# Edge streams of a graph network: PE addresses in runs, one-hots on ScalarE, compares with a PSUM bank

## What was changed

Three things are edited in `stream`, and `prepare` makes other constants for them.

1. `hot` is made by ScalarE instead of VectorE, at the end of its step: Square of (rank - pid) into `off`, then Relu of (1 - off). For whole numbers that is 1 where they are equal, else 0. The first two groups are made ahead of the loop.
2. `ahot` has the tile as its outer index, and is made by eight compares a group, each of 256 elements: a PSUM bank `psI` that holds 0 to 255, with the tile's column of `rel` (now f32) as the scalar of each partition.
3. TensorE's addresses are worked out through byte views (`bitcast(U8)`), for two tiles at once, with `lower_ap` two tiles ahead of their use in `expand`, and for four tiles ahead of the wait on `zeroed` in `collect`, where the three parts share an address.

`psX` and `psY` become one bank, which makes room for `psI`. The transposes that open a chunk's work now wait for `alphad`.

```diff
-            rel=sb("rel", [P, TILES], BF16),
+            rel=sb("rel", [P, TILES]),
-            rankX=sb("rankX", [P, 2 * P, GROUP], BF16),
-            pid=sb("pid", [P, 2]),
+            iota=sb("iota", [P, 2 * P]),
+            pidN=sb("pidN", [P, 2]), one=sb("one", [P, 1]),
...
-        ahot = [sb(f"ahot{s}", [P, 2 * P, GROUP], BF16) for s in range(2)]
+        off = sb("off", [P, 2, GE], BF16)
+        ahot = [sb(f"ahot{s}", [P, GROUP, 2 * P], BF16) for s in range(2)]
...
-        psX, psY = ps("psX"), ps("psY")
+        psX, psI = ps("psX"), ps("psI")
...
+                def onehot(it, s):
+                    g = it * RING + s
+                    a.wait_ge(fed[s % 4], it * (3 * FEED) + (s // 4) * FEED + FEED)
+                    wait(a, made, g - 1)
+                    wait(a, hots, g)
+                    for x in range(2):
+                        a.activation(off[:, x, :], rank[s % 4][:, :], ACT.Square, bias=m["pidN"][:, x:x + 1]).then_inc(apart, 1)
+                    for x in range(2):
+                        a.wait_ge(apart, g * 2 + (x + 1))
+                        last = a.activation(hot[s % 2][:, x, :], off[:, x, :], ACT.Relu, bias=m["one"][:, 0:1], scale=-1.0)
+                    last.then_inc(hots, 1)
...
+                    if within(u + 2, GROUPS):
+                        if known(u):
+                            onehot((u + 2) // RING, (u + 2) % RING)
+                        else:
+                            onehot(it if s + 2 < RING else it + 1, (s + 2) % RING)
...
+                v.tensor_copy(psI[:, 0:2 * P], m["iota"][:, :]).then_inc(xch, 1)
...
-                def onehot(it, s):
-                    g = it * RING + s
-                    v.wait_ge(fed[s % 4], it * (3 * FEED) + (s // 4) * FEED + FEED)
-                    wait(v, made, g - 1)
-                    for a in range(2):
-                        last = v.tensor_scalar(hot[s % 2][:, a, :], rank[s % 4][:, :], m["pid"][:, a:a + 1], None, ALU.is_equal)
-                    last.then_inc(hots, 1)
...
                 def collect_hot(k, ks):
                     wait(v, summed, k * 2 - 2)
-                    v.tensor_tensor(ahot[ks % 2][:, :, :], over(m["rel"][:, bass.ds(k * GROUP, GROUP)], 1, [P, 2 * P, GROUP]),
-                                    m["rankX"][:, :, :], ALU.is_equal).then_inc(ahots, 1)
+                    for j in range(GROUP):
+                        last = v.tensor_scalar(ahot[ks % 2][:, j, :], psI[:, 0:2 * P], m["rel"][:, bass.ds(k * GROUP + j, 1)], None, ALU.is_equal)
+                    last.then_inc(ahots, 1)
...
+                dstB = dstW[:, :, :, :].rearrange("p t w f -> p (t w f)").bitcast(U8)
+                sumB = [psA[h][:, :].bitcast(U8) for h in range(2)]
+                def dst_rows(some):
+                    at = [[[dstB[:, bass.ds(w * (2 * dc) + (part * WINS + a) * (2 * dc), 2 * dc)].bitcast(BF16) for part in range(3)]
+                           for a in range(2)] for w in some]
+                    for one in at:
+                        for a in range(2):
+                            for part in range(3):
+                                pe.lower_ap(one[a][part])
+                    return at
+                def sum_rows(h, w):
+                    at = [sumB[h][:, bass.ds(w * (4 * CW) + a * (4 * CW), 4 * CW)].bitcast(F32) for a in range(2)]
+                    for a in range(2):
+                        pe.lower_ap(at[a])
+                    return at
...
+                    at = dst_rows(windows[0:2])
                     for j in range(GROUP):
-                        w = windows[j]
+                        if j % 2 == 0 and j + 2 < GROUP:
+                            at += dst_rows(windows[j + 2:j + 4])
...
-                                last = pe.matmul(o, hot[s % 2][:, a, j * P:(j + 1) * P], dstAt[a][part][:, bass.ds(w, 1), :],
+                                last = pe.matmul(o, hot[s % 2][:, a, j * P:(j + 1) * P], at[j][a][part],
...
+                        at = [sum_rows(h, windows[FL * h + j]) for j in range(FL)]
                         pe.wait_ge(zeroed, k * 2 + (h + 1))
...
-                                    last = pe.matmul(sums[h][a][:, bass.ds(w, 1), :], ahot[ks % 2][:, a * P:(a + 1) * P, j],
+                                    last = pe.matmul(at[j - FL * h][a], ahot[ks % 2][:, j, a * P:(a + 1) * P],
```

More of the change, by code:

```diff
@@ L18 @@
 BF16 = mybir.dt.bfloat16
+U8 = mybir.dt.uint8
 I32 = mybir.dt.int32
@@ L265, in prepare @@
         LOADS = 10
-        MADE = 22
+        MADE = 23
         with nc.Block() as block:
@@ L328, in _ @@
                        allow_small_or_imprecise_dtypes=True).then_inc(made, 1)
-                g.iota(m["pid"][:, :], pattern=[[P, 2]], base=0, channel_multiplier=1,
+                g.memset(m["one"][:, :], 1.0).then_inc(made, 1)
+                g.iota(m["pidN"][:, :], pattern=[[-P, 2]], base=0, channel_multiplier=-1,
                        allow_small_or_imprecise_dtypes=True).then_inc(made, 1)
@@ L848, in stream @@
         masked = [sem(f"masked{s}") for s in range(3)]
-        hots, made, took, scored, sch, xch, ready, blank, wl, pch, sub, past = (
-            sem(n) for n in ("hots", "made", "took", "scored", "sch", "xch", "ready", "blank", "wl", "pch", "sub", "past"))
+        hots, made, took, scored, sch, xch, ready, blank, wl, pch, sub, past, apart = (
+            sem(n) for n in ("hots", "made", "took", "scored", "sch", "xch", "ready", "blank", "wl", "pch", "sub", "past", "apart"))
         turned, ended, gaveE, carried, gaveC, lowered, exped, backed, alphad = (
@@ L931, in step @@
                         a.wait_ge(backed, xc + 1)
-                        a.activation(alpha[xs][:, :, :].rearrange("p h t -> p (h t)"), psY[:, 384:384 + R], ACT.Copy).then_inc(alphad, 1)
+                        a.activation(alpha[xs][:, :, :].rearrange("p h t -> p (h t)"), psX[:, 256:256 + R], ACT.Copy).then_inc(alphad, 1)
                     if within(k, GROUPS):
@@ L943, in step @@
                         a.wait_ge(backed, xc + 1)
-                        a.activation(alpha[xs][:, 0, :], psY[:, 384:384 + CT], ACT.Copy).then_inc(alphad, 1)
+                        a.activation(alpha[xs][:, 0, :], psX[:, 256:256 + CT], ACT.Copy).then_inc(alphad, 1)
+                    if within(u + 2, GROUPS):
[3 more added lines that the diff above has]
+                            onehot(it if s + 2 < RING else it + 1, (s + 2) % RING)
+                onehot(0, 0)
+                onehot(0, 1)
                 rounds(a, step, END)
@@ L955, in _ @@
                     v.memset(tk1[:, :, :], 0.0).then_inc(xch, 1)
-                FIRST = 3 if i == 3 else 2
+                FIRST = 4 if i == 3 else 3
                 v.wait_ge(xch, FIRST)
@@ L993, in neighbours @@
                     return take.rearrange("a (x n) -> a x n", x=2)[:, :, 0:R - 1]
-                given = psY[0:1, 0:2 * (P + 1)].rearrange("a (x n) -> a x n", x=2)[:, :, 0:R - 1]
+                given = psX[0:1, P:P + 2 * (P + 1)].rearrange("a (x n) -> a x n", x=2)[:, :, 0:R - 1]
                 def highest(xc, xs, xq):
@@ L1017, in highest_all @@
                     v.wait_ge(gaveC, xc + 1)
-                    v.tensor_copy(carry[:, :], psY[0:R, 258:260]).then_inc(sub, 1)
+                    v.tensor_copy(carry[:, :], psX[0:R, 400:402]).then_inc(sub, 1)
                     v.wait_ge(sub, (xc + 1) * (2 if i == 3 else 1) - (1 if i == 3 else 0))
@@ L1118, in step @@
                         flush(k - 2, (ks - 2) % RING)
[L1119 to L1123, removed]
                     if within(k - 1, GROUPS):
@@ L1147, in step @@
                         score(it, s)
-                onehot(0, 0)
-                onehot(0, 1)
                 rounds(v, step, END)
@@ L1195, in give_ends @@
                     pe.sem_inc(past, 1)
-                    pe.transpose(psY[0:1, 0:R], ends[:, 1:2], m["ident"][0:R, 0:R])
-                    pe.transpose(psY[0:1, P:P + R], ends[:, 0:1], m["ident"][0:R, 0:R]).then_inc(sem_out, 1)
+                    pe.transpose(psX[0:1, P:P + R], ends[:, 1:2], m["ident"][0:R, 0:R])
+                    pe.transpose(psX[0:1, 2 * P:2 * P + R], ends[:, 0:1], m["ident"][0:R, 0:R]).then_inc(sem_out, 1)
                 def give_carry(sem_in, value, sem_out):
@@ L1202, in give_carry @@
                     for x in range(2):
-                        last = pe.transpose(psY[0:R, 258 + x:259 + x], car[0:1, x, 0:R], m["ident"][0:1, 0:1])
+                        last = pe.transpose(psX[0:R, 400 + x:401 + x], car[0:1, x, 0:R], m["ident"][0:1, 0:1])
                     last.then_inc(sem_out, 1)
@@ L1209, in step @@
                     if r == 1 and live:
-                        wait(pe, alphad, xc)
                         give_ends(ended, xc + 1, gaveE)
@@ L1214, in step @@
                         pe.sem_inc(past, 1)
-                        pe.transpose(psY[:, 384:384 + R], Ex[:, :], m["ident"][0:R, 0:R]).then_inc(backed, 1)
```

(5 more changed lines are left out.)

3 lines of the change are left out of this document (1 added, 2 removed).

## What the kernel has to compute

```
xl, xr = table(x), other_table(x)           # per node, dense products
score  = f(xl[src], xr[dst], edge data)     # per edge
es     = exp(score - segment_max(score, dst)[dst])
out    = segment_sum(es / segment_sum(es, dst)[dst] * xl[src], dst)
```

## Baseline

| | |
|---|---|
| time, median of 3 runs | 13,585.27 us (13,582.88 to 13,586.3) |
| the profiled execution | 13,576.47 us; its span 13,574.4 us |
| TensorE busy | 10,504.2 us (77%), 102,671 matmuls |
| TensorE weight loads | 8,732.6 us (64%) |
| VectorE busy | 8,519.3 us (63%) |
| ScalarE busy | 2,406.7 us (18%) |
| GpSimd busy | 9,220.1 us (68%) |
| mean granted clock of TensorE | 0.573 |

### Its profile

How to read it: one execution, slowest core, us unless ns; L and a number is a source line. 1 busy time by engine, 2 the same in 40 slices (tenths; PEclk the granted TensorE clock), 3 DMA queues, 4 the chain that set the end, 5 groups by cost and what they waited for, 6 DMA issues and landing times. The chain is left out here.

```text
span 13574.4 us, 346433 instructions
## 1 busy us (share of the span) xinstructions
PE 10504.2 (77%) x102671; PEld 8732.6 (64%) x102672; DVE 8519.3 (63%) x15786; ACT 2406.7 (18%) x4954; POOL 9220.1 (68%) x8386
## 2 busy tenths in 40 slices
PE   2388888857888888488888857888888578888872
PEld 1377777746777777377777735777777357777762
DVE  7567777755777777355555544777777446666664
ACT  0011212111111122022222211111111112222220
POOL 0177777756777776577777735777777257777761
PEclk9855556555555555555555555555555555555555
DMA  0333333323333332222222223232222233333320
GB/s 16 84 75 71 73 73 73 73 42 75 72 72 73 73 71 57 39 55 54 55 54 55 54 54 106 77 78 77 77 78 72 69 96 78 78 78 78 78 64 11
DMA packets 771899, 912.63 MB, mean 67 GB/s; under 512 B 400125, under 2 KB 447616, under 8 KB 769760
## 3 DMA queue, kind: packets, MB, share of 16 engines
q0 software_dynamic: 267232, 390.16, 15.0%
q1 hardware_dynamic: 503008, 498.92, 13.0%
HBM read 791.99 MB, written 96.35 MB: 65 GB/s over the span
## 5 line engine op out<-in xcount | busy, mean ns | idle before, releaser
L914 POOL DMA_INDIRECT bs_gat<-table_b,bs_idx x1568 | 1750.7, 1117 | 506.5 <-issue 477.5
L914 POOL DMA_INDIRECT ds_gat<-table_d,ds_idx x1568 | 1749.3, 1116 | 506.7 <-issue 506.7
L914 POOL DMA_INDIRECT as_gat<-table_a,as_idx x1568 | 1740.9, 1110 | 506.6 <-issue 477.5
L914 POOL DMA_INDIRECT es_gat<-table_e,es_idx x1568 | 1725.7, 1101 | 505.6 <-issue 505.6
L914 POOL DMA_INDIRECT cs_gat<-table_c,cs_idx x1568 | 1731.0, 1104 | 491.0 <-issue 491.0
L1174 PE MATMUL ds_psM<-dstW_d,ds_hot 128*128 x9408 | 1252.7, 232 | 194.4 <-DVEq L1107 72.2
L1174 PE MATMUL es_psM<-dstW_e,es_hot 128*128 x9408 | 1253.5, 226 | 175.9 <-issue 65.3
L1174 PE MATMUL cs_psM<-dstW_c,cs_hot 128*128 x9408 | 1232.0, 183 | 182.3 <-DVEq L1100 68.9
L1174 PEld LDWEIGHTS ds_psM<-dstW_d,ds_hot 128*128 128x128 bf16 x9408 | 972.2, 103 | 481.6 <-issue 241.1
L1174 PEld LDWEIGHTS es_psM<-dstW_e,es_hot 128*128 128x128 bf16 x9408 | 962.6, 102 | 480.8 <-issue 224.4
L1174 PEld LDWEIGHTS cs_psM<-dstW_c,cs_hot 128*128 128x128 bf16 x9408 | 967.5, 103 | 473.0 <-issue 223.3
(11 more groups left out here) (758 smaller groups left out, 17937.2 us busy)
## 6 DMA issues: line engine op xcount, KB each, us to landing
as_rank<-rel_d SPq DMA_DIRECT2D x196, 256.0 KB
as_ea<-in_eaT SPq DMA_DIRECT2D x196, 256.0 KB
bs_rank<-rel_d SPq DMA_DIRECT2D x196, 256.0 KB
bs_ea<-in_eaT SPq DMA_DIRECT2D x196, 256.0 KB
cs_rank<-rel_d SPq DMA_DIRECT2D x196, 256.0 KB, 3.2
ds_rank<-rel_d SPq DMA_DIRECT2D x196, 256.0 KB, 3.3
es_rank<-rel_d SPq DMA_DIRECT2D x196, 256.0 KB, 3.4
table_e<-et_st SPq DMA_DIRECT2D x49, 544.0 KB, 2.7
```

The lines of the kernel that those rows point to most:

```text
L914: g_.indirect_dma_start(gat[s][:, j, :], None, table, bass.IndirectOffsetOnAxis(ap=idxS[s][:, j:j + 1].bitcast(U32), axis=0)).then_inc(got ...
```

## On the chip

Change in run time: -4.4%.

Measured: 12,976.69 us, the median of 4 runs (12,972.49 to 12,977.82), against 13,584.08 (13,579.33 to 13,586.3) for the kernel before, timed beside it. The ratio is 0.9555, with a 95% interval of 0.9543 to 0.9566: faster by 607 us. Forecast: 12,950, range 12,720 to 13,250.

What follows compares the result with a forecast made beforehand. GpSimd's gathers, some held by VectorE operations, were taken to bound the five streams. From the profiled 13,576 us, less 655, plus 20 for coupling, gives 12,941; the median lies 9 above: 12,950, range 12,720 to 13,250.

Steps and rivals of the forecast that it cites:

- GpSimd bounds before: Edge streams: GpSimd runs its 8 gathers a group without a pause, 11.32 us a group in a.
- The law of the held gather: Gathers starting inside certain VectorE operations of length L wait for their last read: L^2 / 2.83 a group, 1.32 us in a.
- Compares 0.39 apart: VectorE's new `ahot` compares from PSUM: 0.39 us each, 3.15 for eight; VectorE's net +1.23 us a group.
- Activations of 1.05: ScalarE's four one-hot activations of 1024 elements: 1.05 us each, 4.25 a group with what lies between.
- VectorE not in the way: VectorE's work plus some 0.7 us of idles is 10.0 a group in a, under GpSimd's 10.75.
- the estimate of 10.75 for d: Layer d: VectorE at 10.0 to 10.3 against GpSimd's 10.5 leaves no slack, so 10.75 us a group, gain 0.62.
- Rival 1: VectorE becomes the bound, compares at 0.475 us, 10.65 a group in a, b and d: 13,140 us; chance 0.13.
- TensorE at 9 to 10: TensorE's group falls from 10.8 to 9 to 10 us, below GpSimd; `expand` 4.2 in c to e, 5.2 in a, b.
- The signs: Trace signs: gather means 1.04 (a), 1.01 (c), score idle mostly for gather's DMA; TensorE waiting microseconds for `hot` means rival 3.
- rival 3: Slower: ScalarE's one-hots come late if `expand` stays at 6.3 us; 13,860, or 13,700 on the way; chance 0.08.
- the 655 forecast for the streams: Sum of the five layers' gains, 3.34 us a group x 196 groups: 655 us.
- the 20 for the coupling: A loss of 20 us because `alpha` now stands behind a one-hot on ScalarE, up to 1 us every fourth group.

Runs made afterwards that it cites:

- experiment 1: The kernel before with only the changed TensorE address arithmetic; one-hots and `ahot` stay on VectorE as they were: 13,590.57 us, ratio 1.0012.
- experiment 6: The changed kernel with `ahot` made as before, by one compare of 2048 elements with both inputs in SBUF: 13,420.31 us, ratio 0.9886.
- experiment 7: The changed kernel with the eight compares reading the same numbers from SBUF instead of the PSUM bank: 13,276.41 us, ratio 0.9806.
- experiment 8: The changed kernel with VectorE's `parts` subtraction moved ahead of the flush: 12,777.13 us, ratio 0.9418.
- experiment 9: The changed kernel with the two Square activations moved between ScalarE's two roundings: 12,886.1 us, ratio 0.9501.
- experiment 2: The changed kernel with the address arithmetic of before: 13,901.3 us, ratio 1.0241.
- experiment 3: The kernel before with the ScalarE one-hots alone, old `ahot` and old addresses: 13,801.53 us, ratio 1.0165.

## Looking back

### Why the prediction was right

- *GpSimd bounds before; free the gathers and the kernel gains.* Right: experiments 1, 6 and 7.
- *The law of the held gather.* Its release, 0.09 us ahead of the recorded end, holds in the changed kernel and in experiment 7. Its size was off by nearly half: 8 x (0.996 - 0.945) = 0.41 us a group are held in a for the 0.75 forecast, and 0.33 in c for 0.5. The formula spreads the gathers evenly over VectorE's time, and the traces show that they are not: all 66 that began inside `res` in a began 0.55 to 0.58 us into its 0.69, and none was held. That it gave the measured 1.32 before was luck: 57 gathers of a began inside `ahot` and were held for 0.25 us a group, where the formula has 158 (1.14 / 1.415 x 196) and 0.46; those that began inside `wtd` were held for 0.34, where it has 0.13. The gathers came out at 0.996 in a for 1.04, 0.986 in c for 1.01. So c and e gained 175 us each for 151 and 147: 8 x (0.986 + 0.305) = 10.33, as measured.
- *Compares 0.39 apart, 3.15 for eight.* They take 3.22 with the last one's length. VectorE's busy time in a is 9.32 us a group (mid-stream) for a forecast of 9.3. But the 8.10 that I started from is too low, since the window of the earlier trace rows ends at the last gather: in mid-stream it was 8.24, so VectorE gained 1.08 for the 1.23 forecast.
- *Activations of 1.05.* They are 1.132 long and start 1.04 apart; four last 4.25, as forecast.
- *VectorE not in the way.* Wrong, in a, b and d, with the forecast price of a compare. I had added 0.7 us of idles to its busy time. There are 1.48 in a: 0.3 for the loop's turn (3.7 / 12), 0.3 ahead of other flushes, 0.2 between the two, 0.15 ahead of `act`, 0.24 for the scans that wait for TensorE's transpose, which waits for `hot`, and 0.3 in short gaps. That makes 10.80: the 10.75 forecast for a and b came out nearly right though GpSimd alone would have needed 8 x (0.996 + 0.305) = 10.41. Experiments 8 and 9, which touch no gather, take most of the difference away.
- *The step that failed is the estimate of 10.75 for d.* It read VectorE's idle ahead of the flush from a and carried it over. In d it is 263.3 / 196 = 1.34 us a group; 9.36 of work and 1.94 of idles make 11.30, and d gained 20 us for 122. The trace of the kernel before would have shown it (1.13 us against 0.32, above). Rival 1's mechanism, VectorE as the bound, holds there through another term than its own (compares at 0.475).
- *TensorE at 9 to 10.* My own terms gave 8.6 in c to e (4.2 + 0.89 + 3.05 + 0.5). It came out much lower: `expand` takes 1.7 us in c, 2.9 in d and 2.7 in e for 4.2, and 4.6 in a and b for 5.2. It paid for nothing in the sum, but it is what makes room for late one-hots.
- *The signs.* Two misled. TensorE waits for `hot` by microseconds in nearly every group, which was to be the sign of rival 3; it only shows that TensorE is done early. And VectorE's idle ahead of the score was to stay mostly for the gather's DMA: in a that wait fell from 308.7 to 32.5 us, since VectorE and no longer GpSimd sets the pace there.
- *Rival 3*, slower if `expand` stays slow, is real and was priced at 13,700 to 13,860: experiments 2 and 3 gave 13,901 and 13,802. The weight of its parts was wrong: it puts most on ScalarE's start behind the compares and 0.2 us on Exp ahead of it, and the traces show the wait of every fourth group, on a TensorE without slack (experiment 3).

In sum, against the 655 forecast for the streams: c and e 53 us more, a and b 15 less, d 102 less, which makes 591, where 655 less the 20 for the coupling were expected. Between the two profiled executions lie 600 us, so 9 are outside the streams; the other 7 of the 607 are there because the profiled execution of the kernel before was that much under its median. The time is only 27 us above the forecast because the errors of c and e on one side and of d on the other partly cancel, and that is luck: without those of c and e it would have been 80 above.

The edits don't add up. Alone they give +0.12% (addresses), -0.15% (compares) and +1.65% (one-hots); in pairs +2.41% (one-hots and compares), -1.14% (one-hots and addresses) and -1.71% (compares and addresses); all three -4.45%. GpSimd at 11.3 us a group and TensorE at 10.8 to 11.1 stood within some 5% of each other. VectorE, with 8.2 of work in a, came near only where the longer compares were added. So each edit alone only moved the bound.

### What to carry to other kernels

Where several engines stand within a few per cent of each other, or an edit will bring them there, sum each one's step with its idles (register loads, loop turns, waits for the others), stage by stage, before saying which one is the bound: a pause read in one stage need not be the same in the next, since the operation ahead of it may be too short to hide it. Here a gather was held by what VectorE did when it started, so a slower operation that reads PSUM can be worth more than a fast one that reads SBUF. And an edit that gains nothing alone may be what makes another one gain.

### What the runs showed that I had not expected

- Eight f32 compares with one SBUF input each, 0.26 us apart, kept a gather for 3.31 us in one group of four; in the others the gathers passed and the compares took some 0.35 us longer (experiment 7). The Trainium skill (SBUF — State Buffer, "Who interferes with whom") says that a tensor_scalar can enter a faster mode which takes ports that GpSimd needs; the runs agree: 0.26 us apart from SBUF, where they hold gathers or are held up, 0.39 from PSUM, where two gathers of 2,186 were held and the eight take 3.20 to 3.23 us in every group.
- One register instruction to a matmul cost `expand` 4.5 of its 6.26 us in c, at an equal granted clock. The shared ones take 74 ns at the median for 46, but there are a quarter as many.
- A load of window registers is 0.6 us on VectorE's sequencer, and the turn of the loop costs VectorE 3 to 5 us; no busy time shows either.
